# Moving half of the softmax scaling of a four-layer cross-attention from VectorE to ScalarE

**Trace summary.** The page is one execution under the profiler, slowest core; times in us unless marked ns, Lnnn a source line. Parts: engine busy times, 40 slices in busy tenths (PEclk is TensorE's granted clock), DMA queues, the critical chain, the costliest instruction groups (busy, mean ns, idle before and its releaser), DMA issues.

```text
span 234.5 us, 4368 instructions; the slowest of 8 cores (230.3 to 234.5 us)
## 1 busy us (share of the span) xinstructions
PE 220.5 (94%) x1542; PEld 196.0 (84%) x1542; DVE 162.5 (69%) x460; ACT 128.2 (55%) x336; POOL 72.6 (31%) x50
## 2 busy tenths in 40 slices
PE   6499999969999999999989999999999799999994
PEld 5359899859988999999878799879988699988892
DVE  1446578976578843766987974578899438868972
ACT  2244378545566442668546664558778425554750
POOL 1033425712544340127935513013862500000000
PEclk9999899979999999999999999999999999999999
DMA  5999799942022586002640403000000000000000
GB/s 107 265 305 306 253 251 325 328 152 89 13 79 89 103 230 207 4 0 49 185 128 14 138 30 91 1 1 3 0 0 4 0 0 4 0 0 3 0 3 20
DMA packets 8292, 22.17 MB, mean 95 GB/s; under 512 B 880, under 2 KB 3808, under 8 KB 7888
## 3 DMA queue, kind: packets, MB, share of 16 engines
q1 hardware_dynamic: 8272, 21.90, 31.7%
HBM read 21.78 MB, written 0.11 MB: 93 GB/s over the span
## 4 chain that ended last, share of the span: by engine, by line
PE 80%; DVE 9%; DMA 3%; issue 3%; ACT 2%; SPq 1%; POOL 1%; DVEq 0%; ACTq 0%
PE bank L353 48%; PE bank L475 9%; PE bank L460 7%; PE bank L517 5%; PE bank L399 4%; PE bank L363 3%; DMA wk_raw<-in_wk 3%; DVE pT_lo L660 2%; PE bank L492 2%; DVE chosen L674 1%; PE bank L453 1%; DVE probs L719 1%; DVE chosen L672 1%; PE bank L424 1%; ACT pT_hi L539 1%
## 5 line engine op out<-in xcount | busy, mean ns | idle before, releaser
L353 PE MATMUL bank<-wv_hi,ctxT_hi 128*125 128x256 f32 (+1 forms) x144 | 44.1, 307 | 1.2 <-DVE v_lo L660 0.8
L353 PE MATMUL bank<-wv_lo,ctxT_hi 128*125 128x256 f32 (+1 forms) x144 | 41.2, 286 | 0.0
L353 PE MATMUL bank<-wv_hi,ctxT_lo 128*125 128x256 f32 (+1 forms) x144 | 41.1, 286 | 0.0
L836 POOL TENSOR_TENSOR wv_lo<-wv_raw,wv_hi 128x1024 fp32r<-128x1024 f32 (+2 forms) x12 | 28.7, 2394 | 36.2 <-ACT wv_hi L539 36.2
L582 ACT ACTIVATE probs<-probs,neg_max 112x375 f32<-112x375 f32 x64 | 38.2, 605 | 3.1 <-DVE neg_max L719 3.1
L836 POOL TENSOR_TENSOR wk_lo<-wk_raw,wk_hi 128x1024 fp32r<-128x1024 f32 (+1 forms) x12 | 27.8, 2318 | 30.1 <-ACT wk_hi L539 30.1
L539 ACT ACTIVATE pT_hi<-bank 125x336 fp32r<-125x336 f32 x64 | 25.3, 446 | 16.2 <-PE bank L475 16.2
L353 PE MATMUL bank<-ctxT_hi,wk_hi 128*128 128x376 f32 x92 | 32.7, 356 | 0.0
L660 DVE TENSOR_TENSOR pT_lo<-bank,pT_hi 125x336 fp32r<-125x336 f32 x64 | 29.5, 501 | 3.5 <-ACT pT_hi L539 3.2
L353 PE MATMUL bank<-ctxT_lo,wk_hi 128*128 128x376 f32 x92 | 30.9, 335 | 0.0
L353 PE MATMUL bank<-ctxT_hi,wk_lo 128*128 128x376 f32 x92 | 30.7, 334 | 0.0
(11 more groups left out here) (95 smaller groups left out, 451.1 us busy)
## 6 DMA issues: line engine op xcount, KB each, us to landing
wv_raw<-in_wv SPq DMA_DIRECT2D x11, 512.0 KB, 4.8
wk_raw<-in_wk SPq DMA_DIRECT2D x11, 512.0 KB, 5.9
wo<-in_wo SPq DMA_DIRECT2D x3, 1024.0 KB, 13.6
x_wq<-in_wq SPq DMA_DIRECT2D x2, 1024.0 KB, 9.4
wk_raw<-in_wk SPq DMA_DIRECT2D x3, 256.0 KB, 7.7
x_wq<-in_wq SPq DMA_DIRECT2D x1, 768.0 KB, 10.0
ctx_raw<-in_ctxT SPq DMA_DIRECT2D x2, 376.0 KB, 6.0
wv_raw<-in_wv_wide SPq DMA_DIRECT2D x1, 640.0 KB, 4.3
```

The costliest lines, as they stand in the source:

```text
L353: last = nc.tensor.matmul(dst, lhs(a, c), rhs(b, c), start=(i == 0), stop=(i == total - 1))
L836: return nc.gpsimd.tensor_tensor(dst, raw, hi.bitcast(F32), ALU.subtract)
```

**Timings so far.**

| what | before |
|---|---|
| time, median of 3 runs | 236.46 us (lowest 236.39) |
| time of the profiled execution | 236.59 us |
| its span, slowest core | 234.5 us (cores 230.3 to 234.5) |
| TensorE busy | 220.5 us, 94% |
| VectorE busy | 162.5 us, 69% |
| ScalarE busy | 128.2 us, 55% |
| GpSimd busy | 72.6 us, 31% |
| granted TensorE clock, mean of each core | 0.984 to 0.993 |

**Computes.**

```python
q = hidden_states @ Wq                  # 112 x 256 @ 256 x 1024
k = encoder_hidden_states @ Wk          # 375 x 512 @ 512 x 1024
v = encoder_hidden_states @ Wv
logits = jnp.einsum('bhqd,bhkd->bhqk', q, k) * scale + col_bias
probs = jax.nn.softmax(logits, axis=-1)         # per head 112 x 375
out = jnp.einsum('bhqk,bhkd->bhqd', probs, v)
out = out.transpose(0, 2, 1, 3).reshape(B, HW, HEADS * HEAD_DIM) @ Wo + bo + residual
```

**Patch.** A table says for each layer and each head of a pair which engine scales it. ScalarE scales both heads in layer 0 and the first head in layers 1 and 2, right behind the two exponentials of that pair; GpSimd keeps the second head in layers 1 and 2, VectorE keeps both in layer 3. VectorE still forms all reciprocals. TensorE waits for the engine that scaled the head that it transposes.

```diff
-POOL_NORM = (0, 1, 1, 0)
+NORM = (("act", "act"), ("act", "pool"), ("act", "pool"), ("dve", "dve"))
...
+def normed(engine, n, e):
+
+    return sum(NORM[i // PAIRS][j] == engine for i in range(n + 1) for j in range(2) if (i, j) <= (n, e))
...
-                    if e == 1 and POOL_NORM[n // PAIRS]:
-                        pe.wait_ge(sems["pool_norm"], pool_heads(n + 1))
-                    else:
-                        pe.wait_ge(sems["dve_norm"], 2 * n - pool_heads(n) + e + 1)
+                    engine = NORM[n // PAIRS][e]
+                    pe.wait_ge(sems[f"{engine}_norm"], normed(engine, n, e))
...
+            def scale_probs(n):
+                for e in range(2):
+                    if NORM[n // PAIRS][e] == "act":
+                        act.wait_ge(sems["dve_inv"], 2 * n + e + 1)
+                        copy(probs[:, n % HELD, e, :], probs[:, n % HELD, e, :], row_inv[:, n % HELD, e:e + 1]).then_inc(sems["act_norm"], 1)
...
                 if scored is not None:
                     exp(scored)
+                    scale_probs(scored)
                     scored = None
...
-                    if e == 0 or not POOL_NORM[n // PAIRS]:
+                    if NORM[n // PAIRS][e] == "dve":
                         dve.wait_ge(sems["dve_inv"], 2 * n + e + 1)
                         nc.vector.tensor_scalar(probs[:, n % HELD, e, :], probs[:, n % HELD, e, :], row_inv[:, n % HELD, e:e + 1], None,
                                                 ALU.mult).then_inc(sems["dve_norm"], 1)
```

More of the change, by code:

```diff
@@ L92 @@
 OUT_LATE = (0, 1, 1, 1)
-POOL_NORM = (0, 1, 1, 0)
+NORM = (("act", "act"), ("act", "pool"), ("act", "pool"), ("dve", "dve"))
 LAGS = ((1, 0), (1, 1), (1, 1), (1, 1))
-def pool_heads(n):
-    return sum(POOL_NORM[i // PAIRS] for i in range(n))
+def normed(engine, n, e):
+    return sum(NORM[i // PAIRS][j] == engine for i in range(n + 1) for j in range(2) if (i, j) <= (n, e))
 def order():
@@ L250, in program @@
             pe_p pe_s pe_t pe_pv pe_wo
-            act_ctx act_wk act_wv act_wk2 act_p act_exp act_t act_o act_root
+            act_ctx act_wk act_wv act_wk2 act_p act_exp act_norm act_t act_o act_root
             dve_ctx dve_p dve_wv dve_max dve_inv dve_norm dve_t dve_o dve_acc dve_step dve_table dve_ms dve_xn
@@ L889, in _ @@
                     scored = None
-                if step[0] == "scores" and POOL_NORM[step[1] // PAIRS]:
+                if step[0] == "scores" and "pool" in NORM[step[1] // PAIRS]:
                     scored = step[1]
```

**Outcome.** The kernel now needs 1.6% less time.

The kernel takes 232.46 us after the change (median of 4 runs, 232.21 to 233.4) against 236.43 us before: a ratio of 0.9841, 95% interval 0.9806 to 0.9875, so 4.0 us or 1.6% faster. The profiled execution took 232.36 us, its slowest core spans 230.2 us (228.8 to 230.2). One run of before, at 248.46 us and 5% slower than the other three, is left out of the ratio.

The account below looks back on a forecast made before the run. The prediction took TensorE to bound the kernel. Half of the first two layers' stalls, 1.5 us, was to come back and the small layer counted as nothing: 236.5 - 1.5 = 235.0 us, likely between 232.8 and 237.3.

Parts of the forecast that it names:

- That the change makes the kernel faster: Whole kernel: 236.5 - 1.5 = 235.0 us; faster by over 2% given 0.11, within 2% 0.85, slower by over 2% 0.04.
- That half of each stall comes back: First and second layer: VectorE reaches its token-bias steps with less backlog, so half of 1.83 and of 1.25 us returns, 1.5 us.
- a mean of 561: VectorE's scalings: mean of 561 ns, so 32 x 0.56 = about 18 us leave VectorE.
- That 4.4 us, the idle time of three windows, are the ceiling of any gain: TensorE's idle 1.83, 1.25 and 1.36 us, where the change can act, cap any gain at 4.4 us, under 2%.
- That the small layer comes out even: Small layer: GpSimd's head gets its reciprocal 0.42 us earlier, ScalarE takes 0.51 us more per pair; counted as nothing.
- 16 us more: ScalarE gets 32 scalings at about 0.51 us each, by its nearest copy between SBUF tiles: 16 us more.
- the strongest way to the other side: ScalarE holds the next split back about 2.2 us; TensorE waits 0.5 us at five pairs, losing 2.5 us: 239.0 us.

**Why the prediction was wrong.**

The main cause of the gain is that VectorE's scalings no longer collide with GpSimd's weight subtractions. Moving only the two scalings of one pair of heads in the first layer, where one of them took 2.61 us beside a 2.40 us subtraction, made that layer 3.54 us shorter, of 3.70 that the whole change made it; and cutting the subtractions into pieces, with all scalings left on their engines, made the kernel 4.9 us faster (ratio 0.9795, 0.9763 to 0.9826), as much as the change itself within the intervals.

- **That the change makes the kernel faster** was forecast, and so was the place: the stalls of the first and second layer, in which VectorE came last. That held. The size did not: 1.5 us forecast, 4.0 measured (232.46 us against 235.0, just below a range of 232.8 to 237.3), and 5.2 in those two layers.
- **That half of each stall comes back**, 1.5 us of 1.83 and 1.25, was the step that failed first. It took the stalls for backlog of VectorE, with two steps that build the bias of later layers (token-bias steps) staying at 2.01 and 3.23 us. They were no long instructions. The first takes 0.42 us when it starts before the subtraction, the second 0.66 us in the kernel after; a scaling ahead of each, itself delayed by a collision, had pushed it into the next one. Without the first collision there was no second, and TensorE's idle time in both stalls went whole. The row with a longest scaling of 2616 ns at a median of 417 pointed to it, and was used only for a mean of 561.
- **That 4.4 us, the idle time of three windows, are the ceiling of any gain** was the second wrong step, on the clock. Behind the first layer's idle stretch the granted clock was 0.75 and 0.68 in the next two windows of 3 us, with TensorE shown as busy, and those slow matmuls are no idle time. Filling the idle stretch with 8 matmuls whose result nothing uses (unread), the stall left in, kept the clock at 1.00 and brought 1.7 us (235.09 us, ratio 0.993). So of the first layer's 3.7 us, 1.6 are clock and 2.1 are left for waiting. The first two layers gave their 5.2 us where their windows lacked 3.1; that the whole gain of 4.0 still lies below 4.4 is luck.
- **That the small layer comes out even** was the third. It was sized as nothing, since GpSimd gets its reciprocal earlier while ScalarE works 0.51 us more per pair. It lost 1.0 us: ScalarE was busy 22 of 25 us there, and twice in the chain that ended last its next split (of a result into a high and a low part), and TensorE behind that, stands behind a scaling of 0.5 to 0.6 us. With the scaling in that layer put back on VectorE alone, the layer took 40.1 us again in place of 41.1. The load itself was not sized too low: 16 us more were forecast for ScalarE, 14.5 measured. That ScalarE's splits, held back behind the scalings, hold up TensorE was named as the strongest way to the other side, and it cost time in this one layer; in the first two TensorE shows no idle time from 25 to 125 us, though ScalarE scaled both heads in the first.
- **The sum as the runs have it**: -3.7 (first layer) - 1.5 (second) + 1.0 (small) = -4.2 us, against 4.0 measured.

The Trainium skill, page "SBUF — State Buffer", section "Who interferes with whom", says that VectorE and GpSimd share a pair of SBUF ports, that a VectorE copy or tensor_scalar in a two-port mode, or a VectorE instruction with two SBUF inputs, contends with GpSimd for them, and that "the other **fully blocks** (not throttle)". The traces agree: the 0.42 us scaling and token-bias step, from SBUF to SBUF, ended 0.22 us behind the subtractions that they met; the step with two SBUF inputs took 3.23 us and ended at 118.52, behind GpSimd's 118.13; the maximum and the low parts, whose first source is in PSUM, were not delayed.

The page "TensorE: Matmul & The Clock Gate" of the Trainium skill, section "Part 1: The HAM clock gate", says that this gate leaves the array's clock at 1.2 or at 2.4 GHz and that activity releases the throttle. The run with 8 unread matmuls agrees as far as it goes: with the idle stretch filled, the clock stayed at its upper level.

**What to carry to other kernels.**

Compare the longest with the median of a VectorE group before using its mean: a tail as long as a GpSimd instruction that runs beside it points to a wait for that instruction, which can push a later one into the next. Then the cure that worked here is to move, shorten or cut up the one that collides, not to take load off. Beside an idle stretch of TensorE look at the granted clock of the windows behind it, since what the stall costs there is counted as busy. And before more work goes on an engine that takes its steps in order, look at the stage where that engine is fullest.

**What the runs showed of the hardware that was not expected.**

The drop of the clock does not follow every stall: on core 2 of before TensorE worked 0.47 us of the window from 45 to 47 us, and the clock stayed at 1.00, while it fell on the other seven cores behind the same stall (to 0.56 to 0.75 in the window from 49 to 52 us). Windows of that core:

```profile
45.00:47.00 2.00, 0.47 (x4) 0.48 (x5) 1.97 (x9) 1.66 (x5) 0.00 (x0) 1.00 0.85 177
47.00:49.00 2.00, 2.00 (x18) 1.93 (x17) 1.82 (x5) 1.17 (x2) 0.00 (x0) 1.00 0.66 258
49.00:52.00 3.00, 3.00 (x27) 2.61 (x26) 1.83 (x7) 1.47 (x5) 2.38 (x1) 1.00 0.01 3
```

Its first layer took 59.04 us, the others' 60.55 to 60.91: the same as with the 8 unread matmuls (59.05), so the two ways of seeing the price of the clock agree. What sets this core apart was not tried.

A ScalarE copy with a scale per partition took 0.60 us for 112x375, one without it 0.51 us for 128x376; two with the scale in a row took 1.11 us.
